# Weight sums, joint blocks and the second maximum laid anew in a gated FFN kernel with an int8-like quantiser

## The chip, the cores and the metric

The kernel runs on one core of a Trainium2 chip. The metric is the device time of one execution in microseconds (us), the median of the runs given. Beside TensorE (PE, matmuls; PEld is its loading of weights) there are VectorE (DVE), ScalarE (ACT) and GpSimd (POOL), and SyncE (SP), which only issues DMA transfers here.

## The reference

x has 128 x 64 rows (8192 tokens) of 256 values. Up-projection to 1024 values and 1024 gates, down-projection of the 1024 products back to 256:

```python
scale = cond @ norm_w.T + 1.0
ms = jnp.mean(x * x, axis=-1, keepdims=True)
h = x * (scale[:, None, :] * jax.lax.rsqrt(ms + EPS))
u = h @ up_w.T
val, gate = jnp.split(u, 2, axis=-1)
h = val * jax.nn.gelu(gate, approximate=False)
hq = h + jax.lax.stop_gradient(act_quant(h) - h)      # round(h * 127 / max|h|) per token
wq = down_w + jax.lax.stop_gradient(weight_quant(down_w) - down_w)   # ternary weights
y = hq @ wq.T
return y + x
```

## The kernel before

The 8192 tokens are 64 groups `g` of 128 (4 groups make a tile of x). A group has two halves `j` of 512 columns, each with a gate (GATE) and a value (VAL) product; `unit(g, j)` numbers them, and three PSUM banks each hold gates and values in turn (`US = 3`), so a unit's bank is free when the unit three before it is through `gelu` or `combine`.

There are three kinds of steps, and each engine's program is one list written out by the loops in its block. Engines run their lists strictly in order and meet only at semaphores.

- Groups 0 and 1 run in float32 from the raw weights `w_in`, while the maxima of the scale and of the weights are taken (`weight_max`), turned and rounded to powers of two (`rows` and `spread` on TensorE, `power_of_two` and `take_power` on VectorE). From these come `recip` and the float16 pairs `w_hi` and `w_lo`.
- Steps 2 to 9 run one group each with three float16 products per block (`project`). In these steps the Winograd-like forms of the weights are made too: GpSimd writes four sums over `w_in` for each half (`weight_sums`, four operations each, in steps 3 and 4), ScalarE takes their high parts (`weight_sum_high`, tile `wt_hi`), VectorE their low parts (`weight_sum_low`, tile `wt_lo`), and VectorE scales `wj_hi` and `wj_lo` (`joint_weights`). The down weights pass through ScalarE (`dw_int`) and VectorE (`dw_q`, `ternary_down_weights`).
- Groups 10 to 61 run as pairs in 52 phases `p` with seven block products of three matmuls (`phase`), and groups 62 and 63 as steps again; then comes `last_group`.

For each group, `scale_h` on VectorE makes the scaled input (tile `h`, in pairs `own`), ScalarE and GpSimd split it (`high_part`, `low_part`, `own_high`, `pair_sums`, `sums_low`), and SyncE turns it by a DMA. `gelu` runs on ScalarE (tile `gel`), `combine(g, j)` on VectorE multiplies value and gate (tile `act_h`), `token_scale(g)` takes the maximum (`tmax`, `tclip`, `trec`), and the quantiser writes `q_grid`, on VectorE (`quantise`) for groups outside `AS_HERE` and on ScalarE (`quantise_here`) inside. SyncE turns `q_grid` to `qT`, TensorE multiplies it by `dw_q` (`down`), and VectorE adds x (`sum_y`, tile `y_out`).

`quantised(g)` says how many groups have been quantised when step g is over, `downed(g)` how many `down` products. `down(g)` waits for `sum_y(g - 2)`, since two banks hold y. The loops that matter are those over `g in range(F32G, W0)` (steps 2 to 9), the phases, and `range(W1, G)` (62 and 63), in the blocks of ScalarE and VectorE:

```python
def quantised(g):
    if g < 8:
        return max(0, g - 2)
    return min(G, g - 1 if g < W1 else g)
```

In phase 0, TensorE waits for `gelu(9, 0)`, `combine(9, 0)`, both transposed pair tiles (`ownT`, `sumsT`), the copy `copy_one(0)` on ScalarE, which stands behind `gelu(9, 1)`, and before `down(5)` for `sum_y(3)`, which on VectorE stands behind `combine(9, 1)`, `token_scale(8)` and `u2_cross(0)`.

## Time and profile before

| | |
|---|---|
| median of 3 runs | 374.42 us (374.22 to 375.2) |
| the profiled execution | 374.54 us, of which the span is 372.8 us |
| PE busy | 365.6 us, 98% |
| DVE, ACT, POOL busy | 311.6, 276.6, 206.4 us |
| granted TensorE clock | full in nearly all of the span |

The profile lists instructions with start and length from the span's start. An instruction of VectorE or ScalarE is listed some 0.08 us longer than the distance to the next one, because the next begins before it has ended; lengths of work in a row are therefore read from start to start.

### The profile page before, as it was taken

To read this page: it belongs to the slowest core of one execution; us is meant where nothing else is said; L and a number is where in the kernel's file an instruction comes from. 1 tells how busy PE (TensorE), PEld (TensorE's weight loads), DVE (VectorE), ACT (ScalarE), POOL (GpSimd) and SP (SyncE) were. 2 spreads that over 40 slices of the span, in tenths; PEclk is the share of its full clock that TensorE was granted. 3 is DMA by queue.
4 is the path that set the end of the run, shared out by engine and by line. 5 is a ranking of instruction groups with operands and counts; after the bars stand their busy time and mean duration, and the time that the engine had idled before them with its cause. 6 is when DMAs were issued, how large, how long until landed. Compare 5 with 4: busy or idle time off the path is not lost.

```text
span 372.8 us, 6550 instructions
## 1 busy us (share of the span) xinstructions
PE 365.6 (98%) x1925; PEld 191.3 (51%) x1925; DVE 311.6 (84%) x619; ACT 276.6 (74%) x496; POOL 206.4 (55%) x286
## 2 busy tenths in 40 slices
PE   7999999899999999999999999999999999999996
PEld 4444454445555555555455555545554555555454
DVE  4799789988898888889888888898888889887776
ACT  2746787678878887887888788788878887777640
POOL 2238625375766657566765756676575657643110
PEclk9999999999999999999999999999999999999999
DMA  7363454965774748586575788866475765547444
GB/s 231 139 205 76 113 113 96 199 170 120 193 146 104 168 95 197 119 202 122 136 144 110 194 113 206 120 143 154 99 194 105 163 121 137 103 78 166 61 115 141
DMA packets 129611, 52.30 MB, mean 140 GB/s; under 512 B 121064, under 2 KB 124968, under 8 KB 129576
## 3 DMA queue, kind: packets, MB, share of 16 engines
q1 hardware_dynamic: 129288, 51.63, 62.2%
q8 instruction: 15, 0.25, 0.3%
q10 hardware_dynamic: 288, 0.26, 0.2%
q14 instruction: 20, 0.16, 0.1%
HBM read 13.60 MB, written 8.52 MB: 59 GB/s over the span
## 4 chain that ended last, share of the span: by engine, by line
PE 75%; DVE 6%; ACT 5%; issue 5%; POOL 2%; POOLq 0%; DVEq 0%; ACTq 0%
PE ps_gate L1189 13%; PE ps_gate L1191 13%; PE ps_gate L1190 13%; PE ps_y L1325 12%; PE ps_val L1191 7%; PE ps_val L1190 7%; PE ps_val L1189 7%; DVE tmax L940 2%; ACT q_grid L662 1%; ACT gel L607 1%; ACT wt_hi L668 1%; ACT squares_out L572 1%; DVE act_h L907 1%; ACT dw_int L716 1%; DVE h L891 0%
## 5 line engine op out<-in xcount | busy, mean ns | idle before, releaser
L940 DVE TENSOR_REDUCE tmax<-act_h 128x1 f32<-128x1024 f32 x63 | 76.4, 1213 | 2.0 <-POOL act_h L492 1.2
L492 POOL TENSOR_TENSOR act_h<-val_b,gel 128x512 f32<-128x512 f32 x52 | 66.0, 1272 | 14.3 <-issue 9.2
L662 ACT ACTIVATE q_grid<-act_h,trec 128x1024 f16<-128x1024 f32 x60 | 68.2, 1138 | 2.3 <-DVE trec L949 2.1
L483 POOL TENSOR_TENSOR sums_hl<-sums,sums_hl 128x512 f16<-128x512 f32 x26 | 30.1, 1158 | 63.2 <-ACT sums_hl L620 63.2
L1325 PE MATMUL ps_y<-dw_q,qT 128*128 128x256 bf16 x488 | 62.8, 273 | 0.9 <-DVE y_out L983 0.9
L922 DVE TENSOR_TENSOR val_b<-ps_gate,cross 128x512 f32<-128x512 f32 x52 | 36.0, 691 | 27.5 <-PE ps_gate L1191 27.4
L1325 PEld LDWEIGHTS ps_y<-dw_q,qT 128*128 128x128 f16 x488 | 47.7, 98 | 18.9 <-DVE y_out L983 1.4
L654 ACT ACTIVATE gel<-ps_gate,comp 128x512 f32<-128x512 f32 x52 | 35.7, 687 | 6.0
L1189 PE MATMUL ps_gate<-wt_hi,sumsT 128*128 128x512 f16 x104 | 39.4, 379 | 0.0
L1191 PE MATMUL ps_gate<-wt_hi,sumsT 128*128 128x512 f16 x104 | 39.4, 379 | 0.0
L1190 PE MATMUL ps_gate<-wt_lo,sumsT 128*128 128x512 f16 x104 | 39.4, 379 | 0.0
L914 DVE TENSOR_TENSOR ps_val<-ps_gate,cross 128x512 f32<-128x512 f32 x52 | 36.4, 699 | 2.9
L931 DVE TENSOR_TENSOR act_h<-ps_val,gel 128x512 f32<-128x512 f32 x52 | 35.9, 691 | 2.8
L638 ACT COPY cross<-ps_val 128x512 f32<-128x512 f32 x52 | 30.5, 586 | 4.6 <-PE ps_val L1191 0.9
L572 ACT ACTIVATE squares_out<-x_sb 128x256 bf16<-128x256 f32 x64 | 26.3, 411 | 5.8 <-DMA x_sb<-x 5.7
L644 ACT ACTIVATE gel<-ps_gate,comp 128x512 f32<-128x512 f32 x26 | 17.9, 688 | 16.3 <-PE ps_gate L1191 16.3
L644 ACT ACTIVATE gel<-ps_val,comp 128x512 f32<-128x512 f32 x26 | 17.9, 687 | 16.1 <-PE ps_val L1191 16.1
L983 DVE SCALAR_TENSOR_TENSOR y_out<-ps_y,deq,x_sb 128x256 f32<-128x256 f32 x61 | 28.8, 475 | 0.0
L885 DVE SCALAR_TENSOR_TENSOR own<-x_sb,rms_s,scale_tok 128x256 f32<-128x256 f32 x52 | 28.2, 580 | 0.0
L469 POOL TENSOR_TENSOR sums<-own 128x128 f32<-128x128 f32 x26 | 11.9, 457 | 28.7 <-DVE own L885 28.7
L478 POOL TENSOR_TENSOR own_hl<-own,own_hl 128x384 f16<-128x384 f32 x26 | 23.8, 914 | 0.0
L1189 PE MATMUL ps_val<-wt_hi,sumsT 128*128 128x512 f16 x52 | 19.7, 379 | 0.6 <-DMA sumsT<-sums_hl 0.6
(178 smaller groups left out, 808.4 us busy)
## 6 DMA issues: line engine op xcount, KB each, us to landing
x_sb<-x SPq DMA_DIRECT2D x15, 512.0 KB, 4.7
out<-y_out SPq DMA_DIRECT2D x15, 512.0 KB, 3.4
scale_tok<-scale_dram SPq DMA_DIRECT2D x15, 128.0 KB
w_in<-up_wT SPq DMA_DIRECT2D x3, 512.0 KB, 7.7
dw<-down_wT SPq DMA_DIRECT2D x1, 1024.0 KB, 6.1
qT<-q_grid SPq DMA_TRANSPOSE x63, 3.2
w_in<-up_wT SPq DMA_DIRECT2D x2, 256.0 KB, 4.2
out<-y_out SPq DMA_DIRECT2D x4, 128.0 KB, 2.3
```

The costliest lines, as they stand in the source:

```text
L492: nc.gpsimd.tensor_tensor(act_h[:, g % HA, j, :], val_b[:, p % 2, :], gel[:, 2 + p % 2, :], ALU.mult)\
L644: nc.scalar.activation(gel[:, p % 2, :], ps_first[p % 2][:, :], ACT.Gelu, scale=comp[:, 1, GATE:GATE + 1])\
L654: nc.scalar.activation(gel[:, 2 + p % 2, :], ps_grow[p % 2][:, :], ACT.Gelu, scale=comp[:, 1, GATE:GATE + 1])\
L662: nc.scalar.activation(q_grid[:, g % 2, :], act_h[:, g % HA, :, :].rearrange("p j c -> p (j c)"), ACT.Copy, scale=trec[:, g % 2:g % 2 + 1] ...
L914: nc.vector.tensor_tensor(ps_cross[p % 2][:, :], ps_grow[p % 2][:, :], cross[:, p % 2, :], ALU.add)\
L922: nc.vector.tensor_tensor(val_b[:, p % 2, :], ps_grow[p % 2][:, :], cross[:, p % 2, :], ALU.add)\
L931: nc.vector.tensor_tensor(act_h[:, g % HA, j, :], ps_cross[p % 2][:, :], gel[:, p % 2, :], ALU.mult)\
L940: nc.vector.tensor_reduce(tmax[:, i:i + 1], act_h[:, g % HA, :, :], AX.XY, ALU.max, apply_absolute_value=True).then_inc(tmax_ready, 1)
L1189: nc.tensor.matmul(bank[:, :], left_hi, hi, start=start, stop=False, skip_group_check=not start)
L1190: nc.tensor.matmul(bank[:, :], left_hi, lo, start=False, stop=False, skip_group_check=not start)
L1191: return nc.tensor.matmul(bank[:, :], left_lo, hi, start=False, stop=True, skip_group_check=not start)
L1325: ins = nc.tensor.matmul(y_bank(g)[:, 0:D], qT[:, g % QS, f, :], dw_q[:, f, :], start=(f == 0), stop=(f == NF - 1))
```

## The change

Line numbers of the kernel before. The diff's core:

```diff
-    AS_HERE = (2, W1)
+    AS_HERE = (0, W1)
 def quantised(g):
-        if g < 8:
+        if g < 9:
             return max(0, g - 2)
-        return min(G, g - 1 if g < W1 else g)
+        return min(G, g - 1 if g <= W1 else g)
...
-        cn_sb = sb("cn_sb", [C, B + D], fp32)
+        cn_sb = sb("cn_sb", [P, B + D], fp32)
-        cond_rep = sb("cond_rep", [C, BT, SP_B], fp32)
+        cond_rep = sb("cond_rep", [P, BT, SP_B], fp32)
# ScalarE, steps 2 to 9
-                if g == 4:
-                    weight_sum_high(0, GATE)
-                    weight_sum_high(0, VAL)
-                if g in (6, 7):
-                    weight_sum_high(1, (GATE, VAL)[g - 6])
+                if 4 <= g < 8:
+                    weight_sum_high((g - 4) // 2, (GATE, VAL)[g % 2])
# ScalarE, steps 62 to 64
-                if g < G:
+                if g == W1:
                     gelu(g, 0)
-                if g == W1:
                     gelu_b(NPH - 1)
                 for i in range(quantised(g - 1), min(quantised(g), AS_HERE[1])):
                     quantise_here(i)
+                if W1 < g < G:
+                    gelu(g, 0)
# VectorE, start
+            nc.vector.memset(cn_sb[C:P, :], 0.0).then_inc(cn_padded, 1)
+            dve.wait_ge(cn_padded, 1)
...
             power_of_two(0, 0, 3)
+            weight_max(1, GATE)
             take_power(0, 0, 3)
...
             combine(0, 0)
-            weight_max(1, GATE)
             weight_max(1, VAL)
# VectorE, steps 2 to 9, at the end of a step
+                if g in (4, 5):
+                    weight_sum_low(0, (GATE, VAL)[g - 4])
                 if g == 5:
                     ternary_down_weights()
-                    weight_sum_low(0, GATE)
                 if g == 6:
-                    weight_sum_low(0, VAL)
-                if g == 7:
                     joint_weights()
-                if g == 9:
-                    weight_sum_low(1, GATE)
+                if g in (7, 8):
+                    weight_sum_low(1, (GATE, VAL)[g - 7])
# VectorE, phase 0
-                if p == 0:
-                    weight_sum_low(1, VAL)
# VectorE, steps 62 and 63
                 if g > W1:
+                    token_scale(W1 - 1)
+                    dequant_scale(W1 - 1)
                     combine(g - 1, 1)
                 sum_downed(g)
-                quantise_step(g)
+                quantise_step(g, g - W1)
# TensorE, start
-            keep_awake(4)
+            keep_awake(5)
+            pe.wait_ge(cn_padded, 1)
             pe.wait_ge(cond_loaded, 16)
             first_scale()
-            keep_awake(1)
             turn_x(1)
...
             half(0, 0, GATE)
+            half(1, 0, GATE)
             half(0, 0, VAL)
             pe.wait_ge(scale_ready, 1)
             rows(0, 0, 3, 3)
-            half(1, 0, GATE)
-            spread(0, 0, 3)
             pe.wait_ge(scale0_ready, 1)
             half(1, 0, VAL)
+            spread(0, 0, 3)
```

TensorE's start, before: the first float32 gate product of group 0, its value product, the turned maxima (`rows`), the gate product of group 1, `spread`, the value product of group 1.

```order
L1341 MATMUL ps_y<-cn_sb 128x256
L1170 MATMUL ps_gate<-w_in,hT 128x512 x2
L1170 MATMUL ps_val<-w_in,hT 128x512 x2
L1158 MATMUL ps_y<-ident,maxima 3x128
L1170 MATMUL ps_gate<-w_in,hT 128x512 x2
L1163 MATMUL ps_y<-top_diag,ones 128x3
L1170 MATMUL ps_val<-w_in,hT 128x512 x2
```

And in the changed kernel:

```order
L1340 MATMUL ps_y<-cn_sb 128x256
L1169 MATMUL ps_gate<-w_in,hT 128x512 x4
L1169 MATMUL ps_val<-w_in,hT 128x512 x2
L1157 MATMUL ps_y<-ident,maxima 3x128
L1169 MATMUL ps_val<-w_in,hT 128x512 x2
L1162 MATMUL ps_y<-top_diag,ones 128x3
L1169 MATMUL ps_gate<-w_in,hT 128x512 x2
```

Both gate products now stand ahead of the first value product, and `spread` behind the second value product.

On ScalarE the steps 4 and 5, before: the two high parts of the first weight sums, squares of x, gelu(4, 0) and gelu(4, 1), the cast of h, the down weights, squares, gelu(5, 0).

```order
L580 CAST h_hl<-h 128x256
L668 ACTIVATE wt_hi<-w_in,recip 128x1024 x2
L572 ACTIVATE squares_out,msq<-x_sb 128x256 x2
L607 ACTIVATE gel<-ps_gate,comp 128x512 x2
L580 CAST h_hl<-h 128x256
L716 ACTIVATE dw_int<-dw,drec 128x2048
L572 ACTIVATE squares_out,msq<-x_sb 128x256 x2
L607 ACTIVATE gel<-ps_gate,comp 128x512
L662 ACTIVATE q_grid<-act_h,trec 128x1024
```

The same place in the changed kernel:

```order
L581 CAST h_hl<-h 128x256
L668 ACTIVATE wt_hi<-w_in,recip 128x1024
L573 ACTIVATE squares_out,msq<-x_sb 128x256 x2
L608 ACTIVATE gel<-ps_gate,comp 128x512
L662 ACTIVATE q_grid<-act_h,trec 128x1024
L608 ACTIVATE gel<-ps_gate,comp 128x512
L581 CAST h_hl<-h 128x256
L716 ACTIVATE dw_int<-dw,drec 128x2048
L668 ACTIVATE wt_hi<-w_in,recip 128x1024
L573 ACTIVATE squares_out,msq<-x_sb 128x256 x2
L608 ACTIVATE gel<-ps_gate,comp 128x512
```

One high part has moved from step 4 into step 5, between `dw_int` and gelu(5, 0), and q of group 1 has come in between the two gelus of group 4.

On VectorE from the second pair's inputs (`own`, step 9) into phase 0, before:

```order
L885 SCALAR_TENSOR_TENSOR own<-x_sb,rms_s,scale_tok 128x256 x2
L907 SCALAR_TENSOR_TENSOR act_h<-ps_val,comp,gel 128x512
L940 TENSOR_REDUCE tmax<-act_h 128x1
L944 TENSOR_SCALAR tclip<-tmax 128x1
L949 RECIPROCAL trec<-tclip 128x1
L955 TENSOR_SCALAR deq<-tclip,dunit 128x1
L983 SCALAR_TENSOR_TENSOR y_out<-ps_y,deq,x_sb 128x256
L907 SCALAR_TENSOR_TENSOR act_h<-ps_val,comp,gel 128x512
L818 SCALAR_TENSOR_TENSOR wt_lo<-w_in,recip,wt_hi 128x1024
L907 SCALAR_TENSOR_TENSOR act_h<-ps_val,comp,gel 128x512
```

And in the changed kernel:

```order
L883 SCALAR_TENSOR_TENSOR own<-x_sb,rms_s,scale_tok 128x256 x2
L905 SCALAR_TENSOR_TENSOR act_h<-ps_val,comp,gel 128x512
L938 TENSOR_REDUCE tmax<-act_h 128x1
L942 TENSOR_SCALAR tclip<-tmax 128x1
L947 RECIPROCAL trec<-tclip 128x1
L953 TENSOR_SCALAR deq<-tclip,dunit 128x1
L938 TENSOR_REDUCE tmax<-act_h 128x1
L942 TENSOR_SCALAR tclip<-tmax 128x1
L947 RECIPROCAL trec<-tclip 128x1
L953 TENSOR_SCALAR deq<-tclip,dunit 128x1
L981 SCALAR_TENSOR_TENSOR y_out<-ps_y,deq,x_sb 128x256
L905 SCALAR_TENSOR_TENSOR act_h<-ps_val,comp,gel 128x512 x2
```

Step 9 now holds two maxima (groups 6 and 7) and no `wt_lo`; the low parts stand in steps 4, 5, 7 and 8, and one maximum has left step 8. On SyncE one transfer of `qT` moves from ahead of the first `ownT` and `sumsT` to behind them, with its q.

## Rows read from the trace of the kernel before

**Rows 1.** Page, part 1: busy us (share), instructions.
```profile
PE 365.6 (98%) x1925; PEld 191.3 (51%) x1925; DVE 311.6 (84%) x619; ACT 276.6 (74%) x496; POOL 206.4 (55%) x286
```

**Rows 2.** Stretches: us, then busy us (instructions) of PE, PEld, DVE, ACT, POOL; clock, DMA.
```profile
200.00:320.00 120.00, 120.00 (x645) 62.90 (x644) 102.85 (x200) 98.02 (x178) 78.56 (x107) 1.00 0.67 140
```

**Rows 3.** Waits of PE: us in total, times, longest.
```profile
PE ps_y L1325 <- DVE y_out L983: 0.9, 1, 0.9
PE ps_val L1170 <- DMA w_in<-up_wT: 0.7, 1, 0.7
PE ps_val L1189 <- DMA sumsT<-sums_hl: 0.6, 1, 0.6
PE ps_gate L1301 <- DVE q_last L974: 0.5, 1, 0.5
```

**Rows 4.** Timeline of DVE, steps 9 and phase 0: start, us, instruction.
```profile
63.60 0.87 DVE L885 SCALAR_TENSOR_TENSOR own<-x_sb,rms_s,scale_tok 128x256 f32<-128x256 f32 x2
...
68.37 1.28 DVE L818 SCALAR_TENSOR_TENSOR wt_lo<-w_in,recip,wt_hi 128x1024 f16<-128x1024 f32 x1
...
70.22 1.21 DVE L940 TENSOR_REDUCE tmax<-act_h 128x1 f32<-128x1024 f32 x1
...
72.52 0.86 DVE L983 SCALAR_TENSOR_TENSOR y_out<-ps_y,deq,x_sb 128x256 f32<-128x256 f32 x2
```

**Rows 5.** Timeline of the start, PE and DVE.
```profile
9.25 1.98 PE L1170 MATMUL ps_val<-w_in,hT 128*128 128x512 f32 x4 [0.74 <-DMA w_in<-up_wT]
...
13.30 1.98 PE L1170 MATMUL ps_val<-w_in,hT 128*128 128x512 f32 x4
...
21.15 0.15 DVE L794 RECIPROCAL recip<-ps_y 128x1 f32<-128x1 f32 x1
...
22.60 0.38 PE L1177 MATMUL ps_gate<-w_hi,hT 128*128 128x512 f16 x1
```

**Rows 6.** Timeline of ACT, steps 4 and 5.
```profile
35.27 2.19 ACT L668 ACTIVATE wt_hi<-w_in,recip 128x1024 f16<-128x1024 f32 x2 [2.07 <-POOL w_in L510]
...
38.16 1.24 ACT L607 ACTIVATE gel<-ps_gate,comp 128x512 f32<-128x512 f32 x2
...
40.76 2.00 ACT L716 ACTIVATE dw_int<-dw,drec 128x2048 int16<-128x2048 f32 x1
...
43.46 0.67 ACT L607 ACTIVATE gel<-ps_gate,comp 128x512 f32<-128x512 f32 x1
```

**Rows 7.** Timeline of POOL and of DVE, steps 4 to 6.
```profile
37.18 1.60 POOL L506 TENSOR_TENSOR w_in<-w_in 128x512 f32<-128x512 f32 x1
38.86 1.27 POOL L508 TENSOR_TENSOR w_in<-w_in 128x512 f32<-128x512 f32 x1
...
36.28 1.37 DVE L966 TENSOR_SCALAR q_grid<-act_h,trec 128x1024 f16<-128x1024 f32 x1
...
39.53 0.89 DVE L891 SCALAR_TENSOR_TENSOR h<-x_sb,rms_s,scale_tok 128x256 f32<-128x256 f32 x1
...
46.64 0.47 DVE L891 SCALAR_TENSOR_TENSOR h<-x_sb,rms_s,scale_tok 128x256 f32<-128x256 f32 x1
```

**Rows 8.** Timeline of DVE, the joint weights in step 7 and what follows.
```profile
56.02 0.22 DVE L805 TENSOR_SCALAR ratio<-power,recip 128x2 f32<-128x2 f32 x1
...
57.71 0.88 DVE L885 SCALAR_TENSOR_TENSOR own<-x_sb,rms_s,scale_tok 128x256 f32<-128x256 f32 x2
```

**Rows 9.** Timeline of ACT, the last gelu of step 9.
```profile
68.55 0.68 ACT L607 ACTIVATE gel<-ps_gate,comp 128x512 f32<-128x512 f32 x1
```

**Rows 10.** Timeline of the end, DVE and ACT.
```profile
357.25 1.15 ACT L662 ACTIVATE q_grid<-act_h,trec 128x1024 f16<-128x1024 f32 x1 [1.88 <-DVE trec L949]
...
359.07 0.75 DVE L907 SCALAR_TENSOR_TENSOR act_h<-ps_val,comp,gel 128x512 f32<-128x512 f32 x1 [1.14 <-ACT gel L607]
...
362.82 0.69 ACT L607 ACTIVATE gel<-ps_gate,comp 128x512 f32<-128x512 f32 x1 [1.90 <-PE ps_gate L1182]
...
364.33 0.47 DVE L995 SCALAR_TENSOR_TENSOR act_h<-ps_val,comp,gel 128x256 f32<-128x256 f32 x1
```

More of the change, by code:

```diff
@@ L233, in cond_bitlinear_ffn @@
         awake_ready = sem("awake_ready")
+        cn_padded = sem("cn_padded")
         const_ready = sem("const_ready")
@@ L354, in store @@
                     .then_inc(y_stored[t % 2], 16)
-            sp.dma_start(cn_sb[:, :], cond_norm).then_inc(cond_loaded, 16)
+            sp.dma_start(cn_sb[0:C, :], cond_norm).then_inc(cond_loaded, 16)
             sp.dma_start(w_in[:, 0, GATE, 0, :], up_wT[:, 0, GATE, 0, :]).then_inc(w_first, 16)
@@ L657, in quantise_here @@
             def quantise_here(g):
-                if g == AS_HERE[0]:
-                    act.wait_ge(q_ready, g)
-                act.wait_ge(qT_loaded[(g - 2) % QS], 16 * ((g - 2) // QS + 1))
+                if g >= 2:
+                    act.wait_ge(qT_loaded[(g - 2) % QS], 16 * ((g - 2) // QS + 1))
                 act.wait_ge(trec_ready, g + 1)
@@ L1042, in _ @@
             nc.vector.memset(awake[:, :], 1.0).then_inc(awake_ready, 1)
+            nc.vector.memset(cn_sb[C:P, :], 0.0).then_inc(cn_padded, 1)
+            dve.wait_ge(cn_padded, 1)
             dve.wait_ge(cond_loaded, 16)
-            nc.vector.tensor_copy(cond_rep[:, :, :], cond_sb[:, 0:BT].unsqueeze(2).broadcast_to([C, BT, SP_B]))\
+            nc.vector.tensor_copy(cond_rep[:, :, :], cond_sb[:, 0:BT].unsqueeze(2).broadcast_to([P, BT, SP_B]))\
                 .then_inc(rep_ready, 1)
@@ L1073, in _, with quantise_step @@
             weight_low(1, VAL)
-            def quantise_step(g):
-                for i in range(quantised(g - 1), quantised(g)):
+            def quantise_step(g, skip=0):
+                for i in range(quantised(g - 1) + skip, quantised(g)):
                     token_scale(i)
```

## Prediction

> **What bounds the kernel now.** I read the page, then the waits of TensorE, then the timelines of the three places where they lie. TensorE is busy in 98% of the span [rows 1], and from 200 to 320 us it is busy in all of it at the full clock [rows 2], so the phases of the middle can't be shortened by this change, which leaves their work alone. What can move lies before the second phase and after the last. TensorE's waits there are few [rows 3]: 0.7 us for the first value weights, 0.6 for sumsT in phase 0, 0.9 for y_out before down(5), 0.5 for q_last at the end. But the wait for y_out is not the whole story: VectorE and ScalarE hand work to each other through steps 4 to 9, and their chain ends in y_out at 72.52 [rows 4]. TensorE can't do down(5) before it, however early it started.
>
> **The start.** With the gate product of group 1 ahead of the first value product, TensorE fills the time in which it waits for w_in; the value product starts at 9.25 before [rows 5]. The gate products take 4 matmuls of 0.43 us each, 1.72. Padding the condition table lets weight loads run ahead of the matmuls that follow it; I read small gaps of some 0.1 us between 64-row and 128-row matmuls in the timeline, and take 0.5 for all of them with the keep-awake product that moved. The first gate product then starts near 6.05, the value product near 9.5 without a wait, the maxima are turned at 11.25, and spread comes at 13.1 against 13.0. The maximum that was moved (1.2 us) fits into VectorE's idle time before the spread is back, so recip comes only 0.15 later. Behind it VectorE has one reduction of 1.2 us less before the second maximum is complete: recip of the second, at 21.15 before [rows 5], comes near 20.2. TensorE reaches group 2 at about 21.3 instead of 22.60 [rows 5]: **1.3 us earlier for TensorE, 1.0 us for VectorE and ScalarE.**
>
> **Steps 2 to 4.** That 1.0 passes through h, low parts and GpSimd's weight sums. VectorE no longer rounds q of groups 0 and 1; its q_grid held up GpSimd once in each set of sums (the one at 37.18 takes 1.60, its like at 38.86 1.27 [rows 7]). The first sums end, and the first wt_hi starts, at 34.1 instead of 35.27 [rows 6]. Two wt_hi in a row took 2.1 to the next; one takes 1.05, squares 0.8: gelu(4, 0) at 36.0 instead of 38.16 [rows 6]. Then 0.7 to combine(4, 0) and 0.67 for it: wt_lo, now in step 4, is due at 37.33.
>
> There it meets GpSimd. The rows show that GpSimd's sums and VectorE's operations on two SBUF inputs exclude each other: h at 39.53 takes 0.89 where its like at 46.64 takes 0.47, and ends at 40.41, 0.28 behind the end of GpSimd's sum (38.86 + 1.27 = 40.13) [rows 7]; q_grid, 0.76 elsewhere, takes 1.37, and GpSimd's sum at 37.18 starts its work only when that has ended. GpSimd's second set, started 0.58 behind the end of the first at 1.36 a sum, comes to its third sum at 37.38. The two requests are 0.05 us apart. If VectorE is first, wt_lo runs to 38.6, the sum to 39.7, and h of group 7 waits for it and ends at 40.0, 0.4 earlier than before. If GpSimd is first, each waits one turn more and h ends at 41.1. I take the first, since VectorE is the earlier by the sum of the rows.
>
> The Trainium skill (SBUF — State Buffer, section "SBUF: two separate sides") says that VectorE with two SBUF inputs and GpSimd share a port pair under an exclusive lock, that whichever starts first has it for its whole instruction and the other fully blocks. By that rule, the starts 37.33 and 37.38 give VectorE the lock; without the lock the h would end at 39.0, and the sum below would be 1.0 less. The trace agrees with the lock in the 0.89 us.
>
> **Steps 5 to 8.** The cast of h and dw_int (1.9 us to the next) follow, and now a wt_hi of 1.05 before gelu(5, 0) [rows 6]: 43.46 - 0.4 + 1.05 = 44.1, **0.65 later than before**. TensorE needs this gelu at about 44.7, so it doesn't wait yet. Step 5's VectorE work is as before (dw_q and one wt_lo), so step 6 starts 0.65 late. In step 6 the joint weights (56.02 to 57.71, 1.7 us [rows 8]) stand where a wt_lo of 1.2 stood, in step 7 a wt_lo stands where they stood: +0.5, then -0.5. The first own comes at 57.71 + 0.65 = 58.4. In step 8 one maximum has gone (1.7 with its clip, reciprocal and dequant scale, from the start of one to that of the next), but combine(8, 0) can't use all of it: it waits for gelu(8, 0), behind own, GpSimd's pair sums and their cast, all 0.65 late, so it comes at 62.4. A wt_lo of 1.2 follows and combine's own 0.67: the second own at 64.3 against 63.60 [rows 4].
>
> **Step 9 and phase 0.** From own at 64.3: own 0.87, combine 0.67, two maxima of 1.7. The second reciprocal is there at 69.2; ScalarE rounds q(7) in 1.05 and only then does gelu(9, 1), at 70.25 against 68.55 [rows 9]. combine(9, 1) at 70.95, 0.67, the maximum of group 8 at 1.7, u2_cross 0.6: y_out at 73.9 against 72.52 [rows 4]. The wt_lo that left phase 0 stood behind y_out and gives nothing to it. TensorE was ready for phase 0 at 67.25, waits for combine(9, 0), then for copy_one behind gelu(9, 1), then for y_out, **1.4 us later than before**. sumsT, 0.6 late before, now comes in time because the second qT is behind it, but nothing is won by that. In phase 1 a wait of 0.2 for copy_one(1), which stood behind late squares, goes: +1.2 at its u2 product, and all later phases keep that.
>
> **The end.** q(61) held gelu(62, 1) back on ScalarE (357.25, then the gelu, then combine at 359.07 [rows 10]). Now the gelu comes before q(61), and token_scale(61) is through when combine can start, at 357.2. After it sum_y(58) has to wait for TensorE (358.9), the maximum of group 62 starts 1.2 earlier, and combine(63, 0) too. Then the floor is gelu(63, 1), which TensorE sets and which ends at 362.82 + 0.69 = 363.5 [rows 10]: the first last part starts at 363.55 instead of 364.33 [rows 10]. **0.76 us earlier**, and nothing behind it stops that: TensorE, which waited 0.5 for q_last [rows 3] and ends its own downs at 366.49, starts to turn q_last 0.67 earlier, and the second half's 0.76.
>
> **The sum.** 374.54 (the profiled execution's own time) + 1.2 - 0.76 = 375.0; the median of the runs is 0.1 under that execution, so 374.9. A measurement of this kernel can tell about 0.3%, 1.1 us, from no change: 373.3 to 375.5 is the same. Bounds of the unknown terms: the padding gives between 0 and 0.6 us, and TensorE's start doesn't decide the chain, so 0.2 on the sum; w_lo of the first half meets GpSimd's low part of group 3 by a margin of 0.1 us, and costs 0.6 if GpSimd wins; the turn of wt_lo is 0 or +1.1; no hold-up of VectorE there is -1.0.
>
> **The rivals.**
> - *GpSimd takes its turn before wt_lo in step 4.* For it: a margin of 0.05 us in a sum of six rows. gelu(5, 0) comes at 45.2, TensorE waits 0.5 for it in step 6 already, y_out at 75.0: 376.0, slower. It decides from wt_lo being 0.05 us later than I have it. Chance 0.27.
> - *VectorE isn't held up in step 4* (it asks while GpSimd is between two sums, and h too). For it: gaps of 0.08 us between sums; against it: two of two such h in these steps were held. 373.8, still the same. Chance 0.15.
> - *The chain isn't the bound, and TensorE's start counts.* If steps 5 to 9 of VectorE and ScalarE have more slack than their rows show, TensorE keeps its 1.3 us and loses part of the 2 us of waits of phase 0 and 1; with the end that is 374.4 - 1.3 - 0.8 - 0.76 = 371.5 with one of the waits gone. Against it: from 44 to 73 us I find VectorE idle for less than 3 us, and each idle piece ended by ScalarE. Chance 0.12, faster.
> - *As forecast*, 374.2 to 375.7. Chance 0.46.
>
> **How the numbers follow.** Faster by over 0.3%: the third rival and a little of the second, 0.14. Slower: nearly all of the first and the forecast case with w_lo held up at the start, 0.34. The same: 0.52. The range 373.0 to 376.5 leaves out most of the third rival and the tail of the first.
>
> **What would show it.** Group 2's first matmul at 21.3. wt_lo of step 4 starting near 37.3, lasting 1.3 (or 2.4 in the first rival), and h of group 7 ending at 40.0 (or 41.1). gelu(5, 0) at 44.1. Two rows of q_grid in step 9 with gelu(9, 1) behind them at 70.3, a wait of TensorE of about 3 us for combine, copy_one and y_out in phase 0, and down(5) at 74.5. At the end, combine(63, 1)'s first part 0.76 us nearer to the last phase than before. I would be wrong by over 1 us if own of the second pair came before 63.5, or if TensorE waited in steps 5 to 8.

## The result, and the profile after

The changed kernel takes 379.99 us in the median of 4 runs (377.33 to 380.55), the kernel before 374.32 beside it: ratio 1.013 [1.008, 1.018], slower by 1.3%. I had predicted 374.9, in 373.0 to 376.5. The profiled execution takes 380.55 us, its span is 378.7.

The page's busy times are in the first row below. The second is a window from 200 to 320 us (us, then busy us (instructions) of PE, PEld, DVE, ACT, POOL; clock, DMA). TensorE is 3.6 us busier than in [rows 1], and the middle is unchanged [rows 2].

```profile
PE 369.2 (97%) x1925; PEld 193.5 (51%) x1925; DVE 311.8 (82%) x618; ACT 279.2 (74%) x498; POOL 208.4 (55%) x286
```
```profile
200.00:320.00 120.00, 120.00 (x644) 62.92 (x643) 102.58 (x201) 98.51 (x178) 76.47 (x105) 1.00 0.65 139
```

TensorE's waits (us in total, times, longest), to be laid beside [rows 3]: the wait for w_in is gone, as are those for sumsT and q_last, but y_out takes 3.8 instead of 0.9, and there are new ones for a gelu (gelu(5, 0), before the matmul at 49.01) and for `spread` at the start (L1162). The wait for `awake` is in the kernel before too.

```profile
PE ps_y L1324 <- DVE y_out L981: 3.8, 2, 3.2
PE ps_gate L1138 <- DVE awake L1040: 1.2, 1, 1.2
PE ps_gate L1176 <- ACT gel L608: 1.0, 1, 1.0
PE ps_y L1162 <- DVE top_diag L787: 0.4, 1, 0.4
```

**The start.** Timeline of PE in the changed kernel:

```profile
3.89 1.27 PE L1138 MATMUL ps_gate<-awake 128*128 128x256 bf16 x5
...
7.84 4.56 PE L1169 MATMUL ps_gate<-w_in,hT 128*128 128x512 f32 x8
...
22.28 0.38 PE L1162 MATMUL ps_y<-top_diag,ones 1*128 1x1 f32 x2 [0.42 <-DVE top_diag L787]
22.59 1.98 PE L1169 MATMUL ps_val<-w_in,hT 128*128 128x512 f32 x4
24.41 0.38 PE L1176 MATMUL ps_gate<-w_hi,hT 128*128 128x512 f16 x1
```

Five keep-awake products take 1.27 us, 0.213 from one to the next; four take 0.74 in the kernel before, whose last spacings are 0.11. The first float32 matmuls are 0.85 us apart, later ones 0.43. So TensorE runs at 1.2 GHz to 9.8 us, where the kernel before had 2.4 GHz from 4 us on. (The clock column shows 1.00 in both for these stretches: the trace's first clock record begins at the rise, at 9.76 us here and 4.00 before, and the time ahead of it is counted as full. The distances between matmuls tell the rate.) Group 2 comes at 24.41 against 22.60 [rows 5], forecast 21.3.

The 0.42 us ahead of `spread` comes from VectorE's w_lo and GpSimd's low parts of groups 2 and 3:

```profile
19.73 1.71 DVE L860 SCALAR_TENSOR_TENSOR w_lo<-w_in,recip,w_hi 128x1024 f16<-128x1024 f32 x1
```
```profile
19.06 1.30 POOL L460 TENSOR_TENSOR h_hl<-h,h_hl 128x256 f16<-128x256 f32 x2 [7.65 <-ACT h_hl L581]
```

The second of the two low parts starts 0.04 us ahead of w_lo, and w_lo takes 1.71 instead of 1.28 us. In the kernel before, both low parts had ended before w_lo began.

**Step 4.** Timelines of DVE and POOL, and of ACT behind them:

```profile
40.46 2.34 DVE L816 SCALAR_TENSOR_TENSOR wt_lo<-w_in,recip,wt_hi 128x1024 f16<-128x1024 f32 x1
42.72 1.48 DVE L889 SCALAR_TENSOR_TENSOR h<-x_sb,rms_s,scale_tok 128x256 f32<-128x256 f32 x1
```
```profile
40.45 1.27 POOL L509 TENSOR_TENSOR w_in<-w_in 128x512 f32<-128x512 f32 x1
41.79 2.12 POOL L511 TENSOR_TENSOR w_in<-w_in 128x512 f32<-128x512 f32 x1
```
```profile
46.45 1.13 ACT L668 ACTIVATE wt_hi<-w_in,recip 128x1024 f16<-128x1024 f32 x1
...
48.29 0.67 ACT L608 ACTIVATE gel<-ps_gate,comp 128x512 f32<-128x512 f32 x1
```

The two requests are 0.01 us apart; GpSimd's third sum goes first (1.27), wt_lo waits (2.34), the fourth sum waits for wt_lo (2.12), h for the fourth sum (1.48). That is the turn of my first rival. The order is: third sum, wt_lo, fourth sum, h. gelu(5, 0) is 4.8 us later than in [rows 6], of which 1.8 is the later group 2.

**Step 9 and phase 0.** Timeline of DVE (the two maxima of step 9, then sum_y(2), then the y_out of phase 0), timeline of PE, and the windows around it:

```profile
68.72 0.87 DVE L883 SCALAR_TENSOR_TENSOR own<-x_sb,rms_s,scale_tok 128x256 f32<-128x256 f32 x2
...
70.18 1.21 DVE L938 TENSOR_REDUCE tmax<-act_h 128x1 f32<-128x1024 f32 x1
...
71.87 1.21 DVE L938 TENSOR_REDUCE tmax<-act_h 128x1 f32<-128x1024 f32 x1
...
73.56 0.47 DVE L981 SCALAR_TENSOR_TENSOR y_out<-ps_y,deq,x_sb 128x256 f32<-128x256 f32 x1
...
79.48 0.87 DVE L981 SCALAR_TENSOR_TENSOR y_out<-ps_y,deq,x_sb 128x256 f32<-128x256 f32 x2
```
```profile
74.09 1.42 PE L1324 MATMUL ps_y<-dw_q,qT 128*128 128x256 bf16 x8 [3.24 <-DVE y_out L981]
75.31 0.63 PE L1188 MATMUL ps_gate<-wj_hi,ownT 128*128 128x512 f16 x1
...
78.17 0.38 PE L1189 MATMUL ps_gate<-wt_lo,sumsT 128*128 128x512 f16 x1
```
```profile
70.00:75.00 5.00, 1.76 (x15) 1.28 (x14) 4.42 (x11) 3.62 (x6) 3.40 (x6) 0.96 0.55 105
75.00:80.00 5.00, 4.41 (x15) 1.59 (x13) 3.43 (x8) 2.03 (x4) 0.00 (x0) 0.70 1.00 225
```

The second down product of step 9 waits 3.24 us for sum_y(2), which stands behind both maxima. Behind that idle time the granted clock is 0.70: matmuls from 75.31 to 77.87 are 0.43 us apart instead of 0.22 (the clock records have half rate from 74.61 to 78.03). y_out comes at 79.48 against 72.52 [rows 4].

**The end.** Timelines of ACT and DVE, against [rows 10]:

```profile
369.61 0.69 ACT L608 ACTIVATE gel<-ps_gate,comp 128x512 f32<-128x512 f32 x1 [1.90 <-PE ps_gate L1181]
```
```profile
370.33 0.48 DVE L993 SCALAR_TENSOR_TENSOR act_h<-ps_val,comp,gel 128x256 f32<-128x256 f32 x1 [0.30 <-ACT gel L608]
```

The first last part follows gelu(63, 1) by 0.72 us; it followed by 1.51 (364.33 - 362.82). The end gives its 0.79.

### The profile page after: what moved, and what is told of

The parts are those of the page before. It is cut to its first block, busy times and chain, and to the rows that moved or that the text cites. A ratio compares the mean times of both kernels' runs of the same rounds, so it can differ in the third digit from the quotient of the medians.

```text
span 378.7 us, 6555 instructions
## 1 busy us (share of the span) xinstructions
PE 369.2 (97%) x1925; PEld 193.5 (51%) x1925; DVE 311.8 (82%) x618; ACT 279.2 (74%) x498; POOL 208.4 (55%) x286
## 4 chain that ended last, share of the span: by engine, by line
PE 89%; DVE 4%; ACT 2%; issue 2%; POOL 2%; DVEq 0%; POOLq 0%; ACTq 0%
PE ps_y L1324 14%; PE ps_gate L1188 13%; PE ps_gate L1190 13%; PE ps_gate L1189 13%; PE ps_val L1188 7%; PE ps_val L1189 7%; PE ps_val L1190 7%; PE ps_gate L1176 1%; PE ps_val L1169 1%; PE ps_gate L1179 1%; PE ps_gate L1181 1%; PE ps_gate L1169 1%; PE ps_val L1181 1%; PE ps_val L1179 1%; PE ps_val L1176 1%
## 5 line engine op out<-in xcount | busy, mean ns | idle before, releaser
L662 ACT ACTIVATE q_grid<-act_h,trec 128x1024 f16<-128x1024 f32 x62 | 70.4, 1138 | 1.3 <-DVE trec L947 1.3
L460 POOL TENSOR_TENSOR h_hl<-h,h_hl 128x256 f16<-128x256 f32 x10 | 6.7, 672 | 27.5 <-ACT h_hl L581 27.5
```

Of the source, the lines that this page charges most:

```text
L662: nc.scalar.activation(q_grid[:, g % 2, :], act_h[:, g % HA, :, :].rearrange("p j c -> p (j c)"), ACT.Copy, scale=trec[:, g % 2:g % 2 + 1] ...
```

## The experiments

All comparisons that follow rest on one observation: **the times of these kernels lie in levels.** In five sets with 140 runs of the kernel before, 73 lie at 373.7 to 375.1 us and 67 at 377.4 to 378.5, and the share moves from set to set (its median was 376.19, 374.71, 374.35, 377.58, 377.72). The first comparison had only four of its runs, 374.08 to 375.2, by chance all in the lower level. So I read three things: the median with its ratio, the lowest time, and, from the trace, distances from group 2's first matmul, which leave the start out. The ratio compares all runs with those of the kernel before made beside them, so it isn't the quotient of two medians of the table, and a large share of the upper level in the kernel before makes it smaller. The lowest times come from different sets, in which the kernel before's own lowest was between 373.66 and 374.04: across sets a difference of lowest times is good to some 0.4 us. The distances are of one profiled execution each. In the table "group 2" is that matmul's start, the other columns are a start (or the span's end) less it; y_out is that of phase 0.

| kernel | median us | ratio [interval] | lowest | group 2 | 1st own | 2nd own | y_out | end |
|---|---|---|---|---|---|---|---|---|
| before | 374.32 | | 373.66 | 22.60 | 35.11 | 41.00 | 49.92 | 350.2 |
| changed | 379.99 | 1.013 [1.008, 1.018] | 377.33 | 24.41 | 38.34 | 44.31 | 55.07 | 354.3 |
| changed_again | 377.74 | 1.007 [1.003, 1.010] | 377.24 | 21.81 | 38.34 | 44.31 | 55.07 | 354.3 |
| changed_old_start | 379.95 | 1.013 [1.009, 1.018] | 378.08 | 26.20 | 37.97 | 43.94 | 54.68 | 353.9 |
| changed_old_maxima | 377.65 | 1.008 [1.004, 1.011] | 376.74 | 22.47 | 38.35 | 45.43 | 54.10 | 353.4 |
| changed_sum_first | 377.98 | 1.006 [1.002, 1.009] | 377.23 | 21.75 | 38.36 | 44.33 | 54.40 | 353.6 |
| changed_low_late | 377.60 | 1.004 [1.000, 1.007] | 376.02 | 22.12 | 37.19 | 43.16 | 53.72 | 353.0 |
| changed_old_weights | 373.52 | 0.995 [0.991, 0.998] | 373.19 | 22.86 | 35.16 | 39.94 | 50.13 | 349.5 |
| weights_old_high_moved | 374.48 | 0.996 [0.993, 0.999] | 373.93 | 22.36 | 35.99 | 40.76 | 50.96 | 350.4 |
| weights_old_low_moved | 375.18 | 0.997 [0.994, 1.000] | 374.61 | 22.25 | 36.39 | 41.16 | 51.35 | 350.8 |
| weights_old_sum_first | 373.96 | 0.995 [0.992, 0.999] | 373.02 | 22.85 | 35.15 | 39.92 | 50.15 | 349.5 |
| weights_old_low_in_8 | 374.65 | 0.998 [0.994, 1.001] | 374.05 | 22.25 | 35.14 | 41.11 | 51.17 | 350.6 |
| before_new_end | 375.34 | 1.000 [0.996, 1.004] | 373.26 | 22.12 | 35.11 | 41.00 | 49.91 | 349.4 |
| before_new_start | 374.94 | 0.998 [0.995, 1.001] | 374.10 | 24.52 | 35.50 | 41.39 | 50.31 | 350.6 |
| before_start_end | 373.96 | 0.995 [0.991, 0.998] | 373.26 | 22.59 | 35.50 | 41.38 | 50.30 | 349.7 |
| before_padding | 374.41 | 0.997 [0.994, 1.000] | 373.92 | 22.54 | 35.12 | 41.00 | 49.91 | 350.2 |
| before_awake_row | 374.48 | 0.998 [0.994, 1.002] | 374.26 | 22.72 | 35.10 | 40.99 | 49.90 | 350.2 |
| before_no_awake | 376.46 | 0.999 [0.995, 1.002] | 374.02 | 25.18 | 35.12 | 41.00 | 49.92 | 350.1 |

**changed_old_start.** Every piece of the start (tables, `keep_awake`, order of the halves, `weight_max(1, GATE)`) as before, the rest changed:
```diff
-            keep_awake(5)
-            pe.wait_ge(cn_padded, 1)
+            keep_awake(4)
...
-            half(1, 0, GATE)
             half(0, 0, VAL)
```

> The changed kernel with the start of the kernel before (condition table of 64 rows, keep-awake products, order of the halves and place of the second maximum). Theory A: the new start costs in itself, since TensorE's matmuls stay at half rate (256 columns 0.213 us apart) to 9.7 us in the changed kernel and only to 4 us before; with the old start they are at full rate from 4 us, group 2's first matmul is at 22.6 instead of 24.4, and 1.8 to 2 us of the 5.7 are gone: 377.5 to 378.2, less still (376) if the lock between GpSimd and VectorE in step 4 falls the other way. Theory B: the start is absorbed, because the chain of VectorE and ScalarE in steps 4 to 9 sets phase 0: 379.5 to 380.5.

379.95, neither theory: group 2 doesn't come at 22.6 as in A. Its trace is the worst start seen: float32 matmuls are 0.85 us apart to 13.7 us, and group 2 comes at 26.20. Three executions lie at 378.1 to 378.4, three at 381.5 to 382.1. So the late rate doesn't need the new start.

**before_new_start.** The opposite: the start's pieces of the change alone, on the kernel before.

> The kernel before with the start of the changed one alone. Theory A: the half rate to 9.7 us comes with this start; group 2 at 24.4, and the chain hands 1.8 to 2.1 us on to the end: 376.2 to 376.5. Theory B: the long half rate is an accident of the execution and not of the start's order; then group 2 is at 21.3 to 21.5 in most executions, and the time is 373.3 to 374.3. My prediction for the start alone was 1.0 us earlier for VectorE and ScalarE: 373.3.

B in the main: 11 of 12 executions lie at 374.1 to 375.4 and one, the profiled, at 376.85. The profiled one has its rise at 10.0 us and group 2 at 24.52. But the gain of the forecast (373.3) is not there either: the lowest is 374.10, 0.3 above that of the kernel before beside it. TensorE waits 0.42 for `spread` in every trace with this start, as above. The distance to the first own is 0.39 longer than before; changed_old_weights, which has this start too but doesn't round q of groups 0 and 1 on VectorE, has 35.16 again.

**before_new_end.** The kernel before with the loops over steps 62 and 63 as changed, and
```diff
-        return min(G, g - 1 if g < W1 else g)
+        return min(G, g - 1 if g <= W1 else g)
```

> The kernel before with the reordered end alone (steps 62 and 63). Theory A: it gives 0.76 to 0.8 us, as the changed kernel's distance from gelu(62, 0) to the end says: 373.5. Rival: it gives nothing by itself, because the wait for q_last takes it: 374.3.

Theory A for the end: 349.4 against 350.2, lowest time 373.26 against 373.80 beside it. Half of its executions lie at 376.7 to 377.7, as with the kernel before.

**changed_old_maxima.**
```diff
-        if g < 9:
+        if g < 8:
```

> The changed kernel with the two maxima of one step back in step 8 (q of group 6 in step 8, as before); all else changed. Theory A: the wait of 3.24 us for sum_y(2), which stands behind two maxima in step 9, is what lets TensorE's rate fall to half at 75.3 us; with one maximum ahead of it the wait is 1.5 us or less, the matmuls at 75 to 78 us are 0.22 apart and not 0.43, and the time is 376 to 377.5. Theory B: the chain to own(1) and y_out carries the lateness, and the maximum only moves from step 9 to 8: the wait in step 9 goes, but down(5) waits as much more, 379.5 to 380.5.

Between both: TensorE's waits there become 2.39 and 1.57 us, a mean clock of 0.995 or less stands in 3 of 7 executions (9 of 16 of the changed kernel), and the end comes 1.0 nearer. The first own is where it was, so 3 us of the loss arise ahead of the maxima.

**changed_old_weights.** `weight_sum_high`, `weight_sum_low` and `joint_weights` placed as before, the rest changed:
```diff
+                if g == 4:
+                    weight_sum_high(0, GATE)
+                    weight_sum_high(0, VAL)
...
-                if g in (7, 8):
-                    weight_sum_low(1, (GATE, VAL)[g - 7])
+                if g == 9:
+                    weight_sum_low(1, GATE)
```

> The changed kernel with the placing of the weight sums' high and low parts and of the joint weights as before (two wt_hi in step 4, wt_lo in steps 5, 6, 9 and phase 0, joint weights in step 7). Theory A: that placing costs 3.2 us from group 2's first matmul to the first own (38.3 against 35.1 us), because wt_lo of step 4 meets GpSimd's sums and is held 1.1 us, because of the wt_hi ahead of gelu(5, 0), and because TensorE then waits 1 us for gelu(5, 0): with the old placing own comes 35.2 to 35.6 us behind group 2's first matmul and the time is about 3 us below the changed kernel's, 374.5 to 377. Theory B: the two maxima in step 9 are the cause, and the placing only shifts idle time: own may come earlier, but y_out comes 54 us or more behind group 2, and the time is 379 to 380.5.

Theory A for the distance (35.16); the time, 373.5, is even below its range. The lowest, 373.19, is 4.05 us below that of changed_again, and 4.04 below that of changed_sum_first, which ran beside it. No execution has a mean clock under 0.999. So this placing carries the whole of the loss that doesn't come from the start, the wait of phase 0 with it: TensorE's longest wait there is now 1.37.

**changed_sum_first.**
```diff
 # VectorE, step 9: quantise_step(9), combine(9, 0)
-    token_scale(6), token_scale(7), sum_downed(9)
+    token_scale(6), sum_downed(9), token_scale(7)
```

> The changed kernel with sum_y(2) in step 9 ahead of the second maximum instead of behind it. Theory A: TensorE's wait of 3.24 us before down(4) goes down by the 1.7 us of a maximum; matmuls at 75 to 78 us are then 0.22 apart, the mean granted clock 1.00 instead of 0.991 to 0.995, and 1.5 to 3 us are gone: 377 to 378.5. Theory B: phase 0 waits for copy_one and y_out behind gelu(9, 1) and combine(9, 1) in any case, so the wait only moves and the rate falls there: 379.5 to 380.5.

TensorE's timeline there, in this kernel:

```profile
69.76 1.05 PE L1327 MATMUL ps_y<-dw_q,qT 128*128 128x256 bf16 x8 [1.56 <-DVE y_out L981]
...
72.20 0.38 PE L1191 MATMUL ps_val<-wt_hi,sumsT 128*128 128x512 f16 x1 [0.74 <-DVE act_h L905]
...
73.64 0.39 PE L1191 MATMUL ps_gate<-wt_hi,sumsT 128*128 128x512 f16 x1 [0.64 <-ACT ps_gate L632]
...
76.68 1.05 PE L1327 MATMUL ps_y<-dw_q,qT 128*128 128x256 bf16 x8 [1.57 <-DVE y_out L981]
```
```profile
70.00:75.00 5.00, 3.62 (x20) 1.51 (x17) 3.73 (x7) 3.86 (x6) 0.85 (x1) 1.00 0.63 119
```

Both theories have half. In place of two waits, 3.24 and 0.60, there are four, none over 1.6 us; the rate stays full (mean clock 0.999 or 1.00 in all 12 executions) and no time is over 378.5. But the lowest, 377.23, is that of the changed kernel: the waiting has only moved.

**changed_low_late.**
```diff
-                if g in (4, 5):
-                    weight_sum_low(0, (GATE, VAL)[g - 4])
                 if g == 5:
                     ternary_down_weights()
+                    weight_sum_low(0, GATE)
                 if g == 6:
+                    weight_sum_low(0, VAL)
                     joint_weights()
```

> The changed kernel with the low parts of the first half in steps 5 and 6 (as before) instead of 4 and 5, so that no wt_lo stands among GpSimd's sums; all else changed. Theory A: wt_lo of step 4 and GpSimd's sum exclude each other, wt_lo takes 2.34 us instead of 1.29 and h of group 7 ends 1.1 us later; with it gone own comes 1 to 1.5 us nearer to group 2's first matmul (37 instead of 38.3 us behind it), and the time is 378.5 to 379.3. Theory B: the wt_hi ahead of gelu(5, 0) and the low parts' own 1.2 us set the chain, and the lock is hidden: own 38 us or more behind group 2, time 379.5 to 381.

Own at 37.19 behind group 2 instead of 38.34, lowest 376.02: theory A for the distance, and the time is below its range. Without wt_lo, h stands right behind the third sum, ahead of the fourth:

```profile
38.17 1.54 DVE L889 SCALAR_TENSOR_TENSOR h<-x_sb,rms_s,scale_tok 128x256 f32<-128x256 f32 x1
```
```profile
39.51 1.34 POOL L511 TENSOR_TENSOR w_in<-w_in 128x512 f32<-128x512 f32 x1
```

The next start on VectorE is 39.64, 17.5 us behind group 2; in the changed kernel it is 19.7 (44.12 - 24.41). Here too TensorE waits 3.29 us for sum_y(2), and 11 of 12 executions have a mean clock of 0.991 to 0.995. Laid beside weights_old_high_moved below, it differs only in the joint weights (step 6 instead of 7) and the low parts of the second half (steps 7 and 8 instead of 9 and phase 0): the first own is 1.20 later (37.19 - 35.99), the second 2.40 (43.16 - 40.76), one low part of 1.2 for each.

**before_start_end.** The edits of before_new_start and before_new_end together.

> The kernel before with the changed start and the changed end, and nothing else: the candidate for a version that beats both. If the end's 0.8 us holds and the start makes the early rise of TensorE's rate likelier (its executions lay at 374.1 to 375.4, those of the kernel before at 373.8 to 374.9 and 377.5 to 378.2): 373.3 to 374.6, median 374.1. If the start gives nothing: as the changed end alone, 373.3 to 377.7.

373.96, all 12 executions at 373.3 to 374.7. The runs of the kernel before beside it have a median of 374.71, 16 of 35 in the upper level and the others around 374.3: the gain is the missing upper level and 0.4 us (lowest 373.26 against 373.66, end 349.7 against 350.2).

**changed_again.** The changed kernel itself.

> The changed kernel itself once more, on the chip of the other runs of this call, for its levels. Theory A: its 5.7 us are a sum of a fixed part, some 3 us from the first own (38.3 us behind group 2's first matmul against 35.1), and of stretches at half rate that come in some executions (to 9.8 us at the start, 75 to 78 us in phase 0): times from 377.3 to 380.6, the low ones with a mean granted clock of 1.00, the high ones of 0.99. Theory B: it always costs 5.7: 380 in nearly all.

Theory A: six executions at 377.2 to 377.5 (clock 1.00), two at 377.95 (0.995), four at 380.0 to 380.1 (0.991). So the half rate behind the idle stretch doesn't come in every execution of the same program. In the trace the rate rises at 4 us, PE:

```profile
5.91 3.88 PE L1169 MATMUL ps_gate<-w_in,hT 128*128 128x512 f32 x8
...
21.81 0.38 PE L1176 MATMUL ps_gate<-w_hi,hT 128*128 128x512 f16 x1
```

Everything behind group 2 is as in the first trace to 0.01 us; 380.55 - 377.95 is 2.6, the difference of the two starts (24.41 - 21.81).

**before_padding.**
```diff
-        cn_sb = sb("cn_sb", [C, B + D], fp32)
+        cn_sb = sb("cn_sb", [P, B + D], fp32)
-        cond_rep = sb("cond_rep", [C, BT, SP_B], fp32)
+        cond_rep = sb("cond_rep", [P, BT, SP_B], fp32)
+            nc.vector.memset(cn_sb[C:P, :], 0.0).then_inc(cn_padded, 1)
```

> The kernel before with the padded condition table alone (tables of 128 rows, products of the condition over 128 rows); keep-awake products, order of the halves and of the maxima as before. Theory A: the padding gives 0.6 us between the rise of TensorE's rate and the first gate product, because the weights of the next product load ahead, and it closes the gaps in which the rise is missed in some executions: nearly all executions at 373.5 to 374.3, almost none at 377.5 and over. Theory B: the two levels of the kernel before (374.3 and 377.7) stay as they are, 0.3 us lower at most, since what makes the rise sure is the row of keep-awake products and the second gate product in the place where TensorE waited for w_in.

Theory A for the levels: 12 executions at 373.9 to 375.8, none in the upper, where 12 of the 35 of the kernel before beside it are; with before_new_start and before_start_end it is 0 of 36 over 377 us. Not for the 0.6 in the time: though its trace has group 2 at 22.54 with a rise at 6.6 us, the lowest time is 373.92 against 374.01 beside it.

**weights_old_sum_first, weights_old_low_in_8.** changed_old_weights with sum_y(2) ahead of the second maximum; then also with `weight_sum_low(1, GATE)` in step 8 instead of 9.

> The changed kernel with the weight sums and joint weights placed as before and sum_y(2) of step 9 ahead of the second maximum. Theory A: TensorE's wait of 1.37 us before down(4) goes, but phase 0 waits for copy_one and y_out as much longer (the chain to y_out is untouched): 373.2 to 373.6, as with the old placing alone (373.52). Theory B: the wait counts: 372.2 to 372.8.

> As weights_old_sum_first, with the low part of the second half's gates in step 8, where one maximum has gone, instead of step 9. Theory A: the chain of VectorE and ScalarE through step 9 sets phase 0: own of the second pair comes up to 1.2 us later, but combine(9, 1) and y_out of phase 0 come no later and up to 0.3 us earlier, and the time is 373.0 to 373.6. Rival: own of the second pair delays its transposes, which TensorE then waits for: 374 to 375.

The first does nothing (373.02 to 375.93), theory A. The second has 41.11 and 51.17 instead of 39.92 and 50.15, the rival: a low part ahead of the second own costs its 1.2 us, and takes back what the maximum that left that step had given (before: 41.00).

**weights_old_high_moved.** changed_old_weights with the high parts as in the changed kernel:
```diff
-                if g == 4:
-                    weight_sum_high(0, GATE)
-                    weight_sum_high(0, VAL)
+                if 4 <= g < 8:
+                    weight_sum_high((g - 4) // 2, (GATE, VAL)[g % 2])
```

> The changed kernel with low parts and joint weights as before, and the high parts as in the changed kernel (one wt_hi each in steps 4 to 7). Theory A: gelu(5, 0) comes 0.83 us later, as a wt_hi less the two squares' place says in the trace of changed_low_late, the first own 0.8 us later (36.0 us behind group 2's first matmul), and the lower level of the times rises from 373.2 to 374.0. Theory B: gelu(5, 0) still comes before TensorE needs it and VectorE's idle time of 1.1 us in step 5 takes it: 373.2 to 373.5.

Theory A: first own +0.83, lowest time +0.74.

**weights_old_low_moved.** changed_old_weights with the low parts of the first half in steps 4 and 5:
```diff
+                if g in (4, 5):
+                    weight_sum_low(0, (GATE, VAL)[g - 4])
                 if g == 5:
                     ternary_down_weights()
-                    weight_sum_low(0, GATE)
-                if g == 6:
-                    weight_sum_low(0, VAL)
```

> The changed kernel with high parts and joint weights as before, and the low parts of the first half in steps 4 and 5 as in the changed kernel. Theory A: wt_lo of step 4 meets GpSimd's fourth sum whichever starts first, and h of group 7 ends 2.2 to 2.5 us later (20.0 us behind group 2's first matmul instead of 17.6); the first own comes 1 to 2.4 us later, since one low part has gone from step 6, and the lower level of the times is 374.3 to 375.6. Theory B: the lock costs only 1.1 us, and the 1.2 us that leave step 6 pay for it: 373.0 to 373.5.

Its rows of DVE and POOL in step 4:

```profile
39.34 1.29 DVE L819 SCALAR_TENSOR_TENSOR wt_lo<-w_in,recip,wt_hi 128x1024 f16<-128x1024 f32 x1
40.56 1.48 DVE L892 SCALAR_TENSOR_TENSOR h<-x_sb,rms_s,scale_tok 128x256 f32<-128x256 f32 x1
```
```profile
39.63 2.12 POOL L511 TENSOR_TENSOR w_in<-w_in 128x512 f32<-128x512 f32 x1
```

Theory A. wt_lo asks later here, when the third sum is ending, and takes its plain 1.29; the fourth sum is held (2.12) and h behind it (1.48). h is through 19.7 us behind group 2 (41.97 - 22.25, the next start), and in the changed kernel 19.7 too (44.12 - 24.41). The order is the same in both, third sum, wt_lo, fourth sum, h, and how long wt_lo waited for it makes no difference. No run has the forecast's order, with wt_lo ahead of the third sum. dw_int moves by 2.0, the first own by 1.23, the lowest time by 1.4.

**before_no_awake, before_awake_row.** The kernel before without these two lines; and with `keep_awake(5)` in the first one's place:
```diff
-            keep_awake(4)
             pe.wait_ge(cond_loaded, 16)
             first_scale()
-            keep_awake(1)
```

> The kernel before without its five keep-awake products between 3.7 and 5.2 us (the first ten stay). What the products do for the time: Theory A: the upper level of the kernel before (377.4 to 378.1 us) is a start in which TensorE's rate rises only at 14 us, as in the trace of changed_old_start; gaps in TensorE's work at 4 to 7 us decide it, so without these products nearly all executions have the upper level, and the trace shows float32 matmuls 0.85 us apart to some 14 us. Theory B: the upper level has another cause, and the share of executions in it stays near one half.

> The kernel before with its five keep-awake products in one row ahead of the condition products, as in the changed kernel, and no padding. Theory A: the padding alone makes the early rise sure, and this order does nothing: both levels (374.3 and 377.7) stay, in about equal shares. Theory B: the closed row is enough by itself: all executions at 374 to 375.5, as with the padding.

PE in before_no_awake:

```profile
7.76 3.78 PE L1170 MATMUL ps_gate<-w_in,hT 128*128 128x512 f32 x4
...
25.18 0.38 PE L1177 MATMUL ps_gate<-w_hi,hT 128*128 128x512 f16 x1
```

Four matmuls take 3.78 us there, 1.98 in [rows 5]. The rise is at 12.5 us. Ten of 12 executions lie at 375.8 to 377.5, and the span is 375.3 with an unchanged rest (350.1): 372.8 + (25.18 - 22.60) = 375.4. So a late start can lift an execution by what separates the levels. That the upper level of the kernel before itself is made of it is not shown, since none of its profiled executions lies there; and whether the five products change the share isn't either: 14 of the 23 runs of the kernel before beside it are in its upper level, and the ratio is 0.999. With the row of five, four of 12 executions are still in the upper level (377.8 to 378.3): the row isn't enough, where the padding alone was. In its trace, with the rise at 4.0 us, the first gate product still starts at 6.54.

## Why the prediction was wrong

In the profiled execution y_out of phase 0 comes at 79.48 instead of 73.9, and the time is 380.55 instead of 375.0 for that execution. Three steps make up nearly all of these 5.6 us: group 2 at 24.41 instead of 21.3 (3.1), the first own 38.34 behind it instead of 37.1 (58.4 - 21.3), which is 1.2 and lies in step 4, and 10.76 instead of 9.6 from the second own to y_out (1.2). Without the late start, as in changed_again (median 377.74), the forecast's range is still missed.

**The start, forecast 21.3.** The padding gives what I took: with the rise at 4 us the first gate product comes at 5.91 against 6.53, and at 6.54 with the row of five but no padding (before_awake_row). But group 2 comes at 21.81, since the margin of 0.1 us of w_lo fell the wrong way (0.42), and since the 0.74 for w_in is there only in some executions (before_new_end has none of it, and group 2 at 22.12 with a rise 1 us later). What I missed is the rate: it rises at 4 to 6.8 us in most traces, at 9.8 and 10.0 in two, at 12.5 and 13.9 in one each. I took the rate of one trace as a property of the kernel. In the profiled execution that is **2.6 us**.

**Steps 2 to 4: the turn.** "If VectorE is first, h ends at 40.0, if GpSimd is first at 41.1", and I took the first. The traces with this placing have h at 19.7 us behind group 2 (19.3 in changed_old_start, which lacks the wait of 0.42), so 41.0 from the forecast's start: the first rival, with its time. The trace agrees with the Trainium skill (SBUF — State Buffer, section "SBUF: two separate sides"): the one that starts first has the pair for its whole instruction, the other is blocked. The lock was right, and the step that failed is the turn: I had VectorE first by 0.05 us, and by the trace GpSimd's third sum is 0.01 ahead. So wt_lo stands behind it, the fourth sum is already waiting when h asks, and h has one sum more ahead of it than I gave it. That this fell the wrong way was chance at such a margin; the rival had its price (1.1, measured 19.7 against 18.7 behind group 2), and I gave it 0.27. Whether the other turn would have saved that much, no run shows.

**Step 5: wt_hi ahead of gelu(5, 0), forecast 1.05.** Measured 0.83. "TensorE doesn't wait yet": it waits 1.0, in step 6, where the rival had 0.5. With wt_hi alone moved (weights_old_high_moved) it doesn't wait, so this too comes from the turn.

**Steps 6 to 8.** Against the old placing the first own moves by three terms: 0.83 (high part), 1.23 (low parts of the first half, with the lock) and one more low part in step 7 at 1.20 (changed_low_late against weights_old_high_moved): 3.3, measured 38.34 - 35.16 = 3.2. Against the kernel before, my forecast had it 2.0 later behind group 2 (37.1 against 35.1), and the turn is what it lacks. Step 8 was right: I had 5.9 us from the first own to the second, measured 5.97, since the low part takes back the maximum's 1.1 (4.78 in changed_old_weights, 5.89 before).

**Step 9 and phase 0, forecast 9.6 from the second own to y_out.** Measured 10.76. I had placed TensorE's whole wait in phase 0 and missed that sum_y(2), which step 9's own down needs, stands behind both maxima. That made one idle stretch of 3.24 us, behind which the rate fell. changed_sum_first, with the same work in another order, has 10.07. In the twelve executions of that kernel the mean clock is 0.999 or 1.00; in the changed kernel it is 0.991 or 0.995 in 9 of 16. So 0.7 of the 1.2 goes with that order; the other 0.5 I haven't taken apart.

**The end, forecast 0.76.** Right: 0.79 in the trace and 0.8 alone.

**The sum again.** 376.0 (first rival) + 0.5 (group 2 at 21.81 instead of 21.3) + 1.4 (y_out 55.07 behind group 2 instead of 53.7) = 377.9; changed_again's profiled execution is 377.95, and with the late start 380.55. That the parts meet the total so closely is no test of them, since each was measured in these same traces. In the lowest times, which have neither a late start nor half rate in phase 0, 377.24 - 373.66 = 3.6: 4.05 for the placing of the weights (377.24 - 373.19), -0.8 for the end, and some 0.3 left for start, rounding and maxima, which is within the 0.4 between sets. The changes that pay are the end, and the padding, with which the upper level didn't come in 36 executions; start and end together (before_start_end), or the whole change without the placing of the weights (changed_old_weights), have ratios of 0.995 [0.992, 0.998] and 0.995 [0.991, 0.998] to the kernel before, much of it the missing upper level, and lie 1% below the median of changed_again. Padding and end alone weren't run together.

Open: what makes the difference between 377.95 and 380.0 in the changed kernel. Its lower mean clock (0.991 against 0.995) suggests a longer stretch at half rate, but no profiled execution has this level without a late start.

## What to carry to other kernels

When two engines exclude each other, write out the whole order of turns up to the result that matters, and price each order; where the first request decides by 0.05 us, the dearer order belongs in the forecast. An operation that is put into an engine's idle time is free only if nothing else holds it there; here one of 1.2 us made h 2.2 later (17.5 to 19.7 behind group 2), because it also cost h its place ahead of the fourth sum. Before trusting a time for a change of 1%, look for levels in many runs of the kernel before, and compare traces from a landmark behind the start.

## What the hardware showed that I had not expected

- The rise of TensorE's rate from 1.2 to 2.4 GHz came between 4 and 14 us after the start in kernels with nearly the same program, and at 4.0 and 9.8 us in two executions of one and the same kernel, 2.6 us apart in group 2. Of the kernel before, 67 of 140 executions took over 377 us; with condition tables of 128 rows instead of 64 it was 0 of 36, in three kernels made from it. The padding doesn't forbid a late rise: 9.8 us and 10.0 us are of kernels that have it.
- The granted clock column read 1.00 while matmuls were 0.85 us apart instead of 0.43 at the start, because the trace's clock records begin only at the rise; in phase 0 it read 0.70 for the same.
- An idle stretch of 3.24 us ahead of phase 0 was followed by 3 us of matmuls at half rate in the profiled executions of the changed kernel, and the mean clock was 0.991 or 0.995 in 9 of 16; in the kernel whose waits there are 1.6 us at most, it was 0.999 or 1.00 in all 12.
